# Side work of an attention layer shares the score regions of PSUM, and the maxima get a third region

**Trace summary.** The page is one execution under the profiler, slowest core; times in us unless marked ns, Lnnn a source line. Parts: engine busy times, 40 slices in busy tenths (PEclk is TensorE's granted clock), DMA queues, the critical chain, the costliest instruction groups (busy, mean ns, idle before and its releaser), DMA issues.

```text
span 11223.2 us, 346007 instructions
## 1 busy us (share of the span) xinstructions
PE 10325.6 (92%) x139471; PEld 4470.2 (40%) x139471; DVE 7259.1 (65%) x24584; ACT 5718.0 (51%) x11896; POOL 962.7 (9%) x862
## 2 busy tenths in 40 slices
PE   7888832999999999999999999999999999999998
PEld 4444410344444444444444444444444444444443
DVE  3555511776677667766776677767776777667774
ACT  1111101465556655665566556655665566556655
POOL 0222211000100010001000100010001000110001
PEclk8888855899999999999999999999999999999999
DMA  2434415000100010001000110011001100110000
GB/s 60 88 79 86 92 49 64 5 10 26 30 19 8 25 34 17 9 21 36 19 8 18 32 25 8 19 29 27 10 13 33 29 9 13 28 32 10 9 12 14
DMA packets 443042, 324.26 MB, mean 29 GB/s; under 512 B 75495, under 2 KB 436424, under 8 KB 440520
## 3 DMA queue, kind: packets, MB, share of 16 engines
q1 hardware_dynamic: 433988, 299.91, 11.5%
q10 hardware_dynamic: 7488, 2.77, 0.5%
HBM read 197.66 MB, written 104.87 MB: 27 GB/s over the span
## 4 chain that ended last, share of the span: by engine, by line
PE 71%; issue 6%; DVE 5%; DMA 1%; SPq 0%; ACT 0%; POOL 0%; DVEq 0%; POOLq 0%; ACTq 0%
PE l_ps L967 47%; PE l_ps L1045 20%; DVE summed L1193 2%; PE l_ps L1059 1%; DVE partial L1193 1%; DMA sums_scratch<-ctx_raw 1%; PE l_ps L1075 1%; PE l_ps L1062 0%; PE l_ps L1076 0%; DVE res L1229 0%; PE l_ps L1069 0%; PE l_ps L1056 0%; DVE neg_max L1202 0%; PE l_ps L1064 0%; DVE neg_max L1205 0%
## 5 line engine op out<-in xcount | busy, mean ns | idle before, releaser
L1154 ACT ACTIVATE p<-l_ps 128x448 f32<-128x448 f32 x10976 | 5315.9, 543 | 3668.9 <-PE l_ps L967 3527.8
L1193 DVE CUSTOM_DVE_ANT_0 summed<-l_ps,pair_bias 128x448 f16<-128x448 f32 x9408 | 5435.8, 621 | 2543.8 <-PE l_ps L967 2512.0
L967 PE MATMUL l_ps<-ks,qs 64*64 64x448 f16 x21952 | 4023.5, 363 | 218.5 <-DVE partial L1193 163.7
L967 PE MATMUL l_ps<-low,id 64*64 64x448 f16 x21952 | 3957.5, 357 | 0.4 <-issue 0.4
L967 PE MATMUL l_ps<-high,id 64*64 64x448 f16 x21952 | 3918.7, 353 | 2.2 <-ACT p L1154 1.0
L967 PE MATMUL l_ps<-qs,ks 64*64 64x448 f16 x21952 | 3916.8, 353 | 0.0
L967 PE MATMUL l_ps<-rows,pick_row 64*64 64x448 f16 x21952 | 3869.7, 349 | 0.0
L1045 PE MATMUL l_ps<-p,v 128*32 128x448 f32 x22400 | 2407.2, 545 | 0.3 <-issue 0.3
L967 PEld LDWEIGHTS l_ps<-ks,qs 64*64 64x64 f16 x21952 | 1185.5, 104 | 2337.7 <-DVE partial L1193 2047.4
L967 PEld LDWEIGHTS l_ps<-high,id 64*64 64x64 f16 x21952 | 1199.7, 106 | 1265.4 <-issue 932.0
L967 PEld LDWEIGHTS l_ps<-qs,ks 64*64 64x64 f16 x21952 | 1203.8, 106 | 394.2 <-issue 0.5
(11 more groups left out here) (130 smaller groups left out, 4300.1 us busy)
## 6 DMA issues: line engine op xcount, KB each, us to landing
stacks_scratch<-parts SPq DMA_DIRECT2D x448, 112.0 KB
x<-in_x SPq DMA_DIRECT2D x16, 1568.0 KB
ks<-stacks_scratch SPq DMA_DIRECT2D x32, 784.0 KB, 9.5
qs<-stacks_scratch SPq DMA_DIRECT2D x224, 112.0 KB, 2.7
recip<-inverse_scratch SPq DMA_DIRECT2D x448, 56.0 KB, 2.0
h_scratch<-x SPq DMA_DIRECT2D x8, 1568.0 KB
w_scratch<-x SPq DMA_DIRECT2D x8, 1568.0 KB
mh<-h_scratch SPq DMA_DIRECT2D x64, 196.0 KB
```

What stands on the lines that cost most here:

```text
L967: last = nc.tensor.matmul(ps[h * BT:(h + 1) * BT, bank, 0:CH], lhs(part, h), rhs(part, h), start=start, stop=True, skip_group_check=not start)
L1154: nc.scalar.activation(p[unit % PB][:], ps[:, EB + unit % 4, 0:CH], ACT.Exp).then_inc(exp_done, 1)
L1193: nc.vector.tensor_tensor_reduce(summed[unit % 2][:], ps[:, AB + unit % 2, 0:CH], bias.rearrange("p s t -> p (s t)"), 1.0, LOWEST, ALU.add ...
```

**Timings so far.**

- median of 3 runs (lowest to highest): 11227.74 us (11227.14 to 11228.54)
- the profiled execution's own time: 11224.98 us
- its span: 11223.2 us
- busy: PE, DVE, ACT: 10325.6, 7259.1, 5718.0 us
- layer 1: first maxima unit, first weights unit, last maxima unit, end: 1954.7, 2030.3, 11108.5, 11223.2 us

**Reference program.**

```python
q, k, v = proj(wq, bq), proj(wk, bk), proj(wv, bv)
scores = jnp.einsum('bhqd,bhkd->bhqk', q, k) / jnp.sqrt(jnp.float32(d_k))
scores = scores + _spatial_bias_matrix(spatial_bias, H, W)[None, None]
attn = jax.nn.softmax(scores, axis=-1)
ctx = jnp.einsum('bhqk,bhkd->bhqd', attn, v)
resid = ctx.transpose(0, 2, 1, 3).reshape(B, S, d_model) @ wo + bo + x_seq
out = (resid - mu) * jax.lax.rsqrt(var + LN_EPS) * ln_gamma + ln_beta
```

**Modification.** The sides leave their own region. All holders of a score region, units and sides, are put into one list (`ring`) in the order in which PE opens them, and a holder takes region `place % 4`. Before PE opens a holder, `emptied` waits until the holder four places earlier was read: by an exponential, by the copy of a side, or for MIX by DVE's addition. The region that is left over becomes the third for maxima (`MAXIMA = 3`), so that `max_unit` waits for unit mu - 3. ACT now makes the exponentials of units 2s - 1 and 2s in slot s, not of 2s and 2s + 1, and so comes to the sides of the slot one exponential earlier. The semaphore `side_free` goes, and with it ACT's waits for its own copies; projections Q, K and V wait for `xt_copied` instead.

```diff
-        EB, AB, CB, MB = 0, 4, 6, 7
+        EB, AB, CB = 0, 4, 7
+        RING, MAXIMA = 4, 3
...
+        for s in slots:
+            if 0 <= s < N * NP:
+                put(2 * s)
+                put(2 * s + 1)
+            for what in sides_at(s):
+                put(what)
+        bank_of = lambda holder: EB + place[holder] % RING
+
+        def emptied(eng, holder):
+
+            at = place[holder] - RING
+            if at < 0:
+                return
+            before = ring[at]
+            if isinstance(before, int):
+                eng.wait_ge(exp_done, before + 1)
+                return
+            what, m = before
+            if what == SIDE_X:
+                eng.wait_ge(xt_copied, m + 1)
+            elif what in (SIDE_Q, SIDE_K):
+                eng.wait_ge(full_ready, 2 * m + what - SIDE_Q + 1)
+            elif what == SIDE_V:
+                eng.wait_ge(v_copied, m + 1)
+            elif what == SIDE_ROWS:
+                eng.wait_ge(rows_copied, m + 1)
+            else:
+                eng.wait_ge(dve_step, (image_of(m) * NB + m % NB) * LINKS + 1)
...
-                if mu >= 2:
-                    pe.wait_ge(max_done, mu - 1)
+                if mu >= MAXIMA:
+                    pe.wait_ge(max_done, mu - MAXIMA + 1)
...
-                halves(AB + mu % 2, e,
+                halves(AB + mu % MAXIMA, e,
...
-                if start and unit >= 4:
-                    pe.wait_ge(exp_done, unit - 3)
-                halves(EB + unit % 4, e, lambda part, h: id64[part, :],
+                if start:
+                    emptied(pe, unit)
+                halves(bank_of(unit), e, lambda part, h: id64[part, :],
...
             def side(what, m):
-                number = side_number[what, m]
-                if number:
-                    pe.wait_ge(side_free, number)
+                bank = bank_of((what, m))
+                emptied(pe, (what, m))
+                if what in (SIDE_Q, SIDE_K, SIDE_V):
+                    pe.wait_ge(xt_copied, m + 1)
...
-                    act.wait_ge(full_ready, 2 * m + is_k + 1)
-                    act.sem_inc(side_free, 1)
...
-                    nc.scalar.copy(rows[m % 2][:], ps[:, MB, 0:CH]).then_inc(rows_copied, 1)
-                    act.wait_ge(rows_copied, m + 1)
-                    act.sem_inc(side_free, 1)
...
-                if 0 <= n < N:
-                    weights(s)
+                if 0 < s <= N * NP:
+                    weights(2 * s - 1)
+                if 0 <= s < N * NP:
+                    weights(2 * s)
                 if n >= 1 and i == 3:
                     copy_context(n - 1)
```

More of the change, by code:

```diff
@@ L766, in layer1, with put @@
                 side_number[SIDE_X + step, m] = m * 4 + step
+        ring, place = [], {}
+        def put(holder):
+            place[holder] = len(ring)
+            ring.append(holder)
+        for m in range(NB):
+            for step in range(4):
+                put((SIDE_X + step, m))
+        for s in slots:
[24 more added lines that the diff above has]
+                eng.wait_ge(dve_step, (image_of(m) * NB + m % NB) * LINKS + 1)
         def weighed_at(s):
@@ L1003, in query_key @@
                 kb, heads = key_blocks(min(i // 2, 24)), heads_of(i)[e]
-                halves(EB + unit % 4, e,
+                halves(bank_of(unit), e,
                        lambda part, h: ks[n // NB % NG][part, heads[h] // 2, token0(*kb[h]):token0(*kb[h]) + BT],
@@ L1055, in side @@
                     for u in range(3):
[L1056 to L1057 removed]
+                        nc.tensor.transpose(ps[:, bank, u * 128:(u + 1) * 128], x_in[m % 2][:, u, :], w["ident"][:])
+                    last = nc.tensor.transpose(ps[:, bank, 384:CH], x_in[m % 2][0:BT, 3, :], w["ident"][0:BT, 0:BT])
                 elif what in (SIDE_Q, SIDE_K):
[L1059 removed]
+                    last = nc.tensor.matmul(ps[:, bank, 0:CH], (wq, wk)[what - SIDE_Q][:], xT[:], start=True, stop=True)
                 elif what == SIDE_V:
                     for u in range(3):
[L1062 removed]
+                        nc.tensor.matmul(ps[:, bank, u * C:(u + 1) * C], xT[:, u * 128:(u + 1) * 128], wv[:], start=True, stop=True)
                     for half in ((0, 1) if m % NB == NB - 1 else (m % NB % 2,)):
[L1064 removed]
+                        last = nc.tensor.matmul(ps[half * BT:half * BT + BT, bank, 3 * C:4 * C], xT[:, 384:CH], wv[:],
                                                 start=True, stop=True)
@@ L1068, in side @@
                     for u in range(3):
-                        nc.tensor.matmul(ps[:, MB, u * 128:(u + 1) * 128], neg_max[:, u, :], id16[:], start=True, stop=True)
-                    last = nc.tensor.matmul(ps[:, MB, 384:CH], neg_max[:, 3, :], id64[:], start=True, stop=True)
+                        nc.tensor.matmul(ps[:, bank, u * 128:(u + 1) * 128], neg_max[:, u, :], id16[:], start=True, stop=True)
+                    last = nc.tensor.matmul(ps[:, bank, 384:CH], neg_max[:, 3, :], id64[:], start=True, stop=True)
                 else:
@@ L1074, in side @@
                         cols = slice(u * 128, (u + 1) * 128)
-                        nc.tensor.matmul(ps[:, MB, cols], ctx0[:, m % NB, cols], wo[:, 0, :], start=True, stop=False)
-                        last = nc.tensor.matmul(ps[:, MB, cols], ctx1[:, cols], wo[:, 1, :], start=False, stop=True)
+                        nc.tensor.matmul(ps[:, bank, cols], ctx0[:, m % NB, cols], wo[:, 0, :], start=True, stop=False)
+                        last = nc.tensor.matmul(ps[:, bank, cols], ctx1[:, cols], wo[:, 1, :], start=False, stop=True)
                 last.then_inc(side_ready, 1)
@@ L1104, in side @@
             def side(what, m):
-                number = side_number[what, m]
+                number, bank = side_number[what, m], bank_of((what, m))
                 if what == SIDE_X:
                     act.wait_ge(side_ready, number + 1)
-                    nc.scalar.copy(xT[:], ps[:, MB, 0:CH]).then_inc(side_free, 1)
+                    nc.scalar.copy(xT[:], ps[:, bank, 0:CH]).then_inc(xt_copied, 1)
                 elif what in (SIDE_Q, SIDE_K):
@@ L1113, in side @@
                         act.wait_ge(staged, (2 * m + is_k - 1) * 2)
-                    nc.scalar.activation(full[is_k][:], ps[:, MB, 0:CH], ACT.Identity, bias=(bq, bk)[is_k][:],
+                    nc.scalar.activation(full[is_k][:], ps[:, bank, 0:CH], ACT.Identity, bias=(bq, bk)[is_k][:],
                                          scale=1.0 if is_k else DK ** -0.5).then_inc(full_ready, 1)
-                    act.wait_ge(full_ready, 2 * m + is_k + 1)
-                    act.sem_inc(side_free, 1)
                 elif what == SIDE_V:
@@ L1142, in side, with weights @@
                         act.wait_ge(exp_ready, (m - 1) * NP * 2)
-                    nc.scalar.copy(rows[m % 2][:], ps[:, MB, 0:CH]).then_inc(rows_copied, 1)
-                    act.wait_ge(rows_copied, m + 1)
[L1145 to L1154, removed]
+                    nc.scalar.copy(rows[m % 2][:], ps[:, bank, 0:CH]).then_inc(rows_copied, 1)
+            def weights(unit):
+                act.wait_ge(exp_ready, unit + 1)
+                if unit == 1:
+                    act.wait_ge(folded_in, 17)
+                if unit >= PB:
+                    act.wait_ge(pv_done, tile_of(unit - PB) + 1)
+                nc.scalar.activation(p[unit % PB][:], ps[:, bank_of(unit), 0:CH], ACT.Exp).then_inc(exp_done, 1)
             def copy_context(k):
```

14 lines of the change are left out of this document (6 added, 8 removed).

**Outcome.** Run time went down by 7.7%.

| | before | changed |
|---|---|---|
| median (lowest to highest), 4 runs each on one chip | 11227.44 us (11224.44 to 11228.54) | 10360.96 us (10357.34 to 10373.92) |
| the profiled execution's own time | 11224.98 us | 10373.92 us |
| its span | 11223.2 us | 10372.1 us |

The ratio is 0.9231, 95% interval 0.9215 to 0.9247: 866 us gained, where 750 were forecast. The profiled execution is the slowest of the four, 13 us above the median.

A forecast was written before the change was run, and what follows sets the result against it. PE sets the pace, but its maxima groups wait for DVE inside stretches because PE may run only two units ahead. Terms summed to 782 us, taken as 750: 10475 us from 11225, range 10360 to 10740.

The forecast's parts named there:

- The recurrence: In a four-slot stretch, group k starts no earlier than DVE's start on unit k - 3 plus 0.69; eighth at 3.72, not 4.28.
- plain stretches: Four-slot stretches between weighings without sides, `join` or normalization steps: 0.56 us gained in each of about 720, 403 us.
- The prices of the ring: With sides sharing score regions, the third unit behind a side waits 0.24 us; behind SIDE_ROWS 26 us net gain remains.
- Behind SIDE_MIX: Two slots behind it, a score unit waits for DVE's residual addition; 0.31 ahead and 0.61 behind gained, 52 us.
- `join`: In 112 stretches DVE's next unit starts 1.36 later, after the fourth unit; eighth group 4.51 instead of 5.10, 66 us gained.
- the short stretches: Stretches of two and three slots, 112 each: 0.31 + 0.47 us less waiting for maxima regions, 87 us gained.
- The deduction: From the summed gain of 782 us it took 750, since every missed wait takes from it and none adds.
- ACT's order: Moved exponentials and ACT's dropped waits for its own copies: put at nothing.
- The exponentials do not gate: Rival: ACT's exponentials become the gate, some 0.2 us a stretch, 246 us lost, 10720 us; chance 0.14.
- DVE's unit still costs 0.55: Rival: a DVE unit costs 0.62 when units wait, eighth group 0.26 later, 245 us lost, 10720 us; chance 0.06.
- nothing is gained: Rival: DVE is the gate over the whole period and the third region just moves the wait, 11225 us; chance 0.03.
- The slower rival: At 364 sides PE waits for the side's reader before opening the fourth unit behind; 2.3 us each gives 11312; chance 0.02.

The follow-up runs named there:

- The fillers: Changed kernel plus one DVE memset of 0.82 us a block in `join`'s stretch, behind the fourth unit of maxima: 10458.35 us; behind the fifth: 10366.9 us.

**Why the prediction was right, and where it was off.**

**Right in its mechanism.** DVE was late inside a stretch and idle between stretches; the third region moves the idle time. The recurrence from three intervals (0.55 between starts, 0.69 from start to reuse, 0.95 a slot) gave the eighth group at 3.72 (measured 3.68), the weighing at 4.0 (3.99), the idle time at 1.2 (1.19) and the sum of plain stretches, 403 us; that the last is exact is luck, since 720 stretches at 0.56 were forecast and 669 at 0.60 came. The two runs with two regions for maxima lose nearly all of the gain.

**The prices of the ring held.** 0.24 was forecast behind SIDE_ROWS; there the first two slots stand 1.22 apart instead of 0.97, a wait of 0.25:

```profile
5356.73 0.38 PE L1006 MATMUL l_ps<-high,id 64*64 64x448 f16 x2
...
5357.95 0.38 PE L1006 MATMUL l_ps<-high,id 64*64 64x448 f16 x2
```

Behind SIDE_MIX the two slots up to the weighing take 2.60, where they took 3.31 (6162.08 to 6165.39); with 0.31 ahead that makes 55 us (forecast 52). The weighing before, then the two slots with the change:

```profile
6165.39 0.58 PE L1045 MATMUL l_ps<-p,v 128*32 128x448 f32 x4
...
4720.67 0.38 PE L1006 MATMUL l_ps<-high,id 64*64 64x448 f16 x2
...
4723.27 0.58 PE L1084 MATMUL l_ps<-p,v 128*32 128x448 f32 x4
```

**The mis-sized term: `join`.** The prediction says "after the fourth unit". Its own rows hold the refutation: the last unit ahead of `join` starts 3.05 after the stretch (6014.78 in the earlier trace rows less 6011.73 in the earlier trace rows), and by the recurrence the fourth starts at 2.46, the fifth at 3.01. One more subtraction would have shown it. With the fifth, the eighth group needs only 3.01 + 0.69 = 3.70, and the term is (5.10 - 3.70) x 112 = 157 instead of 66 us: 91 more. (The table has 139, since `join`'s stretches that a projection cuts count under projections.) The fillers show both places. The other rows err less, and both ways: plain stretches with slots 10 to 13 gave 16 more than forecast (0.60 in 766 for 0.56 in 720, less 97 x 0.44 = 43 for the late sums), projections 10 more, three rows together 5 more, `norm` 20 and the short stretches 10 less. So the sum was low by 74.

**The deduction.** "Every wait that I missed takes from it and none adds": a missed wait did take some 48 us, the sums behind the keys, more than the 32 held back; but the mis-sized term added more, so "none adds" was wrong. ACT's order, put at nothing, may have added up to 26 us. That the time still lies inside the range, by 1 us, is luck.

**The rivals.** The exponentials do not gate: in the plain stretch only the eighth group waits at all, and PE's waits for exponentials rose by 80 us over 364 sides, about 0.22 a side. DVE's unit still costs 0.55 from start to start, whatever its row's length of 0.62. That nothing is gained is refuted by 866 us: the emptying limited bursts, not the period, and DVE's idle 1.72 us were the row that said so. This rival is the case of the Trainium skill's "PSUM Bottleneck" (TensorEngine Tiling (Array Packing), Performance Considerations), by which emptying PSUM may become the limit once the matmuls are faster; the trace agrees with it inside a burst alone. The slower rival needed 2.06 us a side; the one read above costs 0.25.

**What to carry to other kernels.**

A buffer more can help a consumer that falls behind in a burst and is idle later in the same period; read both from starts, and price the buffer by the recurrence over one period. Here a stop on the consumer cost all or nothing by its place in the burst: count from the rows which item it stands behind, and check the count against the recurrence. When a stage gets shorter, the transfers that it used to cover need not: look on each queue for what was issued ahead of the small transfer that someone waits for. Gains of single edits did not add up here, since a shift of one wait moved others; read the waiting by place again after each.

**What the runs showed that was not expected.**

Four stores of 1.8 KB landed only 8.8 us after their issue, behind two loads of 784 KB issued 2.7 us before them on the same queue; moving those loads took 48 us from the time. A shift of one side by one slot, with no instruction more, made the kernel 50 us slower: most of it was paid in 14 stretches, each waiting for one such small transfer.
